# V as the stationary operand in two narrow-head attentions, transposed scores in one of them, and the two sequences of the first phase one half-turn apart

**Profile.** The page is one execution under the profiler, slowest core; times in us unless marked ns, Lnnn a source line. Parts: engine busy times, 40 slices in busy tenths (PEclk is TensorE's granted clock), DMA queues, the critical chain, the costliest instruction groups (busy, mean ns, idle before and its releaser), DMA issues.

```text
span 1776.9 us, 21720 instructions
## 1 busy us (share of the span) xinstructions
PE 1396.5 (79%) x7028; PEld 1068.9 (60%) x7032; DVE 1187.1 (67%) x2672; ACT 591.7 (33%) x1743; POOL 365.0 (21%) x276
## 2 busy tenths in 40 slices
PE   3378873888738887388878999998969687786998
PEld 2245652456524565245657888886756566575887
DVE  6775557756577565775647777778576665756776
ACT  1234432344323443234432222221515142431322
POOL 1020010200102001020034544532020110205441
PEclk9799986899868998689988999997889788887999
DMA  9200000000000000000035111110000000000110
GB/s 317 97 7 1 1 1 0 6 0 0 1 0 6 0 0 1 0 0 0 0 113 132 44 53 44 44 53 1 1 6 0 6 0 6 0 0 27 45 35 24
DMA packets 59358, 47.65 MB, mean 27 GB/s; under 512 B 6896, under 2 KB 56464, under 8 KB 58672
## 3 DMA queue, kind: packets, MB, share of 16 engines
q1 hardware_dynamic: 59312, 47.16, 8.9%
HBM read 46.09 MB, written 1.05 MB: 27 GB/s over the span
## 4 chain that ended last, share of the span: by engine, by line
PE 57%; DVE 20%; issue 17%; ACT 3%; POOL 1%; DMA 0%; DVEq 0%; SPq 0%; POOLq 0%
PE bank L673 47%; PE bank L842 5%; DVE pairs L1326 2%; PE bank L991 2%; PE bank L827 1%; ACT pairs L1057 1%; POOL pairs L615 1%; DVE pairs L1545 1%; DVE pairs L1332 1%; DVE pairs L1320 1%; DVE pairs L1319 1%; ACT pairs L1245 1%; PE bank L698 1%; DVE pairs L1482 1%; DVE pairs L1557 1%
## 5 line engine op out<-in xcount | busy, mean ns | idle before, releaser
L673 PE MATMUL bank<-parts 128*128 128x512 f32 (+1 forms) x2400 | 427.5, 341 | 19.3 <-DVE arena L1671 13.3
L673 PEld LDWEIGHTS bank<-parts 128*128 128x128 f32 x2400 | 375.5, 193 | 71.2 <-DVE arena L1671 14.2
L673 PE MATMUL bank<-pairs 128*128 128x128 f32 (+3 forms) x1600 | 333.2, 349 | 17.6 <-ACT pairs L1057 11.9
L1057 ACT ACTIVATE pairs<-bank 128x512 f32<-128x512 f32 (+4 forms) x264 | 137.5, 538 | 521.5 <-PE bank L673 171.9
L615 POOL TENSOR_TENSOR pairs<-pairs,neg_half 128x1 f32<-128x1 f32 x104 | 62.2, 598 | 1098.7 <-DVE pairs L1327 1098.7
L673 PEld LDWEIGHTS bank<-pairs 128*128 128x128 f32 x1600 | 225.6, 204 | 85.4 <-issue 68.6
L673 PE MATMUL bank<-arena,pairs 128*128 128x512 f32 (+3 forms) x636 | 229.3, 513 | 18.9 <-ACT pairs L1057 9.8
L673 PEld LDWEIGHTS bank<-arena,pairs 128*128 128x128 f32 (+1 forms) x640 | 115.8, 187 | 112.2 <-issue 76.8
L1703 DVE SCALAR_TENSOR_TENSOR x_sb<-bank,arena,x_sb 128x256 f32<-128x256 f32 x400 | 165.8, 476 | 21.0 <-PE bank L673 19.6
L842 PE MATMUL bank<-arena,pairs 128*128 128x256 f32 x512 | 119.9, 382 | 20.1 <-ACT pairs L1057 20.1
L583 POOL TENSOR_TENSOR parts<-arena,ones 128x768 fp32r<-128x768 f32 x50 | 93.5, 1869 | 199.5 <-PE bank L673 192.2
(11 more groups left out here) (157 smaller groups left out, 1736.6 us busy)
## 6 DMA issues: line engine op xcount, KB each, us to landing
arena<-L_ffn_weg SPq DMA_DIRECT2D x32, 128.0 KB, 2.1
arena<-L_ffn_weu SPq DMA_DIRECT2D x32, 128.0 KB, 2.3
arena<-L_ffn_wed SPq DMA_DIRECT2D x32, 128.0 KB, 2.3
arena<-L_ffn_W SPq DMA_DIRECT2D x2, 1024.0 KB, 6.0
arena<-ctx SPq DMA_DIRECT2D x16, 128.0 KB, 2.2
arena<-L_xattn_Wq SPq DMA_DIRECT2D x1, 2048.0 KB, 13.8
arena<-L_xattn_Wo SPq DMA_DIRECT2D x1, 2048.0 KB, 17.5
arena<-L_ffn_wq SPq DMA_DIRECT2D x1, 2048.0 KB, 11.0
```

The lines of the kernel that those rows point to most:

```text
L673: ins = pe.matmul(o, l, r, start=(k == 0), stop=(k == len(pairs) - 1))
L1057: return act.activation(o, src, ACT.Copy, scale=scale)
```

**Timings so far.**

| | us |
|---|---|
| median of three runs | 1778.82 |
| profiled execution: its own time | 1778.84 |
| profiled execution: span | 1776.9 |
| PE busy | 1396.5 (79%) |
| PE weight loads busy | 1068.9 (60%) |
| DVE busy | 1187.1 (67%) |
| ACT busy | 591.7 (33%) |
| POOL busy | 365.0 (21%) |

**Reference program.**

```python
# layer 0: 16 heads of 16, keys and values from the 128 rows of ctx
scores = clip(q @ k.T / 4, -50, 50)          # then -50 throughout for a masked sequence
probs  = softmax(scores); delta = LN(scale * ((probs @ v) @ Wo.T + bo))
# layer 0 ffn: block-quantised input, gelu, block-quantised hidden row
# layer 1: attention with 16 heads of 128 (4 kv heads), then another of the same size, causal, then experts (32, top 4)
# layer 2: 32 query heads of 8 on 8 kv heads, queries and keys from x and ctx
probs  = softmax(q @ k.T / sqrt(8)); y = (probs @ v) @ Wfc.T + bfc
# layer 2 ffn, layer 3 attention (a decayed sum over ctx), experts (16, top 2)
```

**Patch.** In the first attention the exponential is taken from PSUM and clipped afterwards, V (16 columns and a column of ones per head) becomes the stationary operand, so that the output has heads on partitions, and it is copied and transposed back. In the 32-head attention the keys are laid out by group in zero-padded tiles, all queries of a sequence are the moving operand in 512 columns, and the scores come twice: once with queries on partitions for the maxima, and once transposed, with the maxima added by extra rows of the contraction. The exponential then covers 512 columns at a time without a bias, and V with a column of ones is the stationary operand. In phase 1 the back half of one sequence is woven with the front half of the other; the first front half and the last back half stand alone. `PACE` is set anew for the new order.

```diff
-            w.va = w.v[:, 0:16 * 17].rearrange("p (h d) -> p h d", h=16)
+            w.va = w.v.rearrange("p (h d) -> p h d", h=16)
...
-        wq2, wk2, wkx2, wv2, wo2 = take(DC, D), take(DC, 64), take(DC, D), take(DC, 64), take(DC, D)
+        wq2, wk2, wkp2, wv2, wo2 = take(DC, D), take(DC, 64), take(DC, P), take(DC, 64), take(DC, D)
+        wqp2 = take(DC, 4, P)
         bo2 = take(D)
+        kexp = [take(8, P) for _ in range(PAIR)]
         up_q, dn_q = take(DC, 1024, dt=I32), take(8, D, dt=I32)
...
         def staggered(eng, name, front, back):
 
-            with eng.Fori(0, TURNS) as i:
-                weave(name, ("front0", front(i, 0)), ("front1", front(i, 1)))
-                weave(name, ("back0", back(i, 0)), ("back1", back(i, 1)))
+            weave(name, ("front", front(0, 0)))
+            with eng.Fori(0, TURNS - 1) as i:
+                j = (i + 1, -1)
+                weave(name, ("back", back(i, 0)), ("front", front(j, 1)))
+                weave(name, ("back", back(j, 1)), ("front", front((i, 1), 0)))
+            weave(name, ("back", back(TURNS - 1, 0)), ("front", front(TURNS - 1, 1)))
+            weave(name, ("back", back(TURNS - 1, 1)))
 
...
+            for n, t in enumerate((wqp2, wkp2)):
+                pool.memset(t, 0.0).then_inc(s("padded"), 1)
+                pool.wait_ge(s("padded"), n + 1)
             for c in range(DC):
-                pool.tensor_copy(wkx2[:, c, :].rearrange("p (g r d) -> p g r d", g=8, r=4),
-                                 wk2[:, c, :].rearrange("p (g d) -> p g d", g=8).unsqueeze(2).to_broadcast([P, 8, 4, 8]))\
-                    .then_inc(s("wkx2"), 1)
+                pool.tensor_copy(wkp2[:, c, :].rearrange("p (j n) -> p j n", j=4)[:, :, 0:16],
+                                 wk2[:, c, :].rearrange("p (j n) -> p j n", j=4)).then_inc(s("padded"), 1)
+                for r in range(4):
+                    ins = pool.tensor_copy(wqp2[:, c, r, :].rearrange("p (j g d) -> p j g d", j=4, g=4)[:, :, 0:2, :],
+                                           wq2[:, c, :].rearrange("p (j g r d) -> p j g r d", j=4, g=2, r=4)[:, :, :, r, :])
+                ins.then_inc(s("padded"), 1)
...
-                    pe.wait_ge(st("l0x_exp", p), nth(i, 4, j))
-                    for h in range(4 * j, 4 * j + 4):
-                        ins = mm(b[0][:, h * 17:(h + 1) * 17], [(w.big1[:, h * P:(h + 1) * P], w.va[:, h, :])])
+                    pe.wait_ge(st("l0x_clip", p), nth(i, 4, j))
+                    for n in range(4):
+                        h, k = 4 * j + n, j * 512 + n * P
+                        ins = pe.matmul(b[0][32 * n:32 * n + 17, j * P:(j + 1) * P], w.va[:, h, 0:17],
+                                        w.big1[:, k:k + P], start=True, stop=True)
                     if j == 3:
                         ins.then_inc(st("l0x_pv", p), 1)
+                yield
+                pe.wait_ge(st("cross_o", p), nth(i, 1))
+                for j in range(4):
+                    ins = pe.transpose(b[1][:, j * P:(j + 1) * P], w.big2[:, 512 + j * P:512 + (j + 1) * P], ident[:])
+                ins.then_inc(st("cross_back", p), 1)
                 yield
                 turn(i, p, "l0x_o", w.h0, 1)
...
-                pe.wait_ge(s("wkx2"), 2)
+                pe.wait_ge(s("padded"), 6)
                 pe.wait_ge(st("ct", p), of_turn(i, 16, 16 * (TURNS + 1)))
-                for m in range(DC):
-                    ins = mm(b[3][:, m * P:(m + 1) * P],
-                             [(wkx2[:, c, m * P:(m + 1) * P], w.ct[:, c, :]) for c in range(DC)])
-                ins.then_inc(st("cross_k", p), 1)
+                mm(b[3][:, 0:P], [(wkp2[:, c, :], w.ct[:, c, :]) for c in range(DC)]).then_inc(st("cross_k", p), 1)
                 mm(b[2][:, 0:64], [(w.ct[:, c, :], wv2[:, c, :]) for c in range(DC)]).then_inc(st("cross_v", p), 1)
                 yield
                 turn(i, p, "l2x_hn", w.hn, 0)
                 yield
                 pe.wait_ge(st("rows_moved", p), moved_nth(i, "l2x_hn"))
-                for m in range(DC):
-                    ins = mm(b[1][:, m * P:(m + 1) * P],
-                             [(wq2[:, c, m * P:(m + 1) * P], w.hT[:, c, :]) for c in range(DC)])
+                for r in range(4):
+                    ins = mm(b[1][:, r * P:(r + 1) * P], [(wqp2[:, c, r, :], w.hT[:, c, :]) for c in range(DC)])
                 ins.then_inc(st("cross_q", p), 1)
 
-                def scores(u):
-                    if u == 0:
+                for k in range(8):
+                    yield
+                    a, j = k // 4, k % 4
+                    if k == 0:
+                        pe.wait_ge(st("cross_keys", p), nth(i, 1, TURNS))
+                        pe.wait_ge(st("cross_qs", p), nth(i, 1, TURNS))
+                    if k == 2:
                         pe.wait_ge(st("cross_values", p), nth(i, 1, TURNS))
-                        pe.wait_ge(st("cross_qs", p), nth(i, 1, TURNS))
-                    if u >= 2:
-                        pe.wait_ge(st("gqa_exp", p), eighth(i, u - 2))
-                    if u % 4 == 0:
-                        pe.wait_ge(st(f"cross_wide{u // 4}", p), nth(i, 1, TURNS))
-                    big = (w.big0, w.big1)[u // 4]
-                    mm(b[u % 2][:], [(w.qT[:, u // 4, :], big[:, (u % 4) * 512:(u % 4 + 1) * 512])])\
-                        .then_inc(st("gqa_s", p), 1)
-
-                def turn_probs(u):
-                    pe.wait_ge(st("gqa_exp", p), eighth(i, u))
-                    if u >= 1:
-                        pe.wait_ge(st("gqa_pTs", p), eighth(i, u - 1))
+                    if a:
+                        pe.wait_ge(st("gqa_max", p), eighth(i, j))
+                    r, half = j, 4 * a
+                    ins = pe.matmul(b[j][:], w.big2[:, r * P:(r + 1) * P],
+                                    kexp[p][:, half:half + 4, :], start=True, stop=True)
+                    ins.then_inc(st("gqa_s", p), 1)
+                yield
+                pe.wait_ge(st("gqa_max", p), eighth(i, 7))
+                for r in range(4):
+                    ins = pe.transpose(b[0][:, r * P:(r + 1) * P], w.big2[:, 512 + r * P:512 + (r + 1) * P], ident[:])
+                ins.then_inc(st("cross_wide0", p), 1)
+
+                def scores(f):
+                    g = 2 * (f % 4) + f // 4
+                    if f == 0:
+                        pe.wait_ge(st("cross_wide1", p), nth(i, 1, TURNS))
+                    if f >= 2:
+                        pe.wait_ge(st("gqa_exp", p), eighth(i, f - 2))
+                    pe.matmul(b[EXP_BANK[f % 2]][:], kexp[p][:, g, :], w.big2[:, 0:512], start=True, stop=True)\
+                        .then_inc(st("gqa_pT", p), 1)
+
+                def values(f):
+                    pe.wait_ge(st("gqa_exp", p), eighth(i, f))
+                    j = f % 4
+                    g = 2 * j + f // 4
+                    ins = pe.matmul(b[2 + f // 4][32 * j:32 * j + 9, :], w.v[:, g * 32:g * 32 + 9],
+                                    (w.big0, w.big1)[f // 4][:, j * 512:(j + 1) * 512], start=True, stop=True)
+                    if j == 3:
+                        ins.then_inc(st("gqa_pv", p), 1)
+
+                def back(a):
+                    pe.wait_ge(st("cross_o", p), nth(i, 2, TURNS + a))
                     for r in range(4):
-                        k = (u % 2) * 512 + r * P
-                        ins = pe.transpose(b[PT_BANK][:, r * P:(r + 1) * P], w.big2[:, k:k + P], ident[:])
-                    ins.then_inc(st("gqa_pT", p), 1)
-
-                def values(u):
-                    pe.wait_ge(st("gqa_pTs", p), eighth(i, u))
-                    for r in range(4):
-                        h, k = 4 * u + r, 1024 + (u % 2) * 512 + r * P
-                        ins = mm(b[O_BANK][:, h * 8:(h + 1) * 8], [(w.big2[:, k:k + P], w.v[:, u * 8:(u + 1) * 8])])
-                    ins.then_inc(st("gqa_pv", p), 1)
-
-                yield
-                scores(0)
-                scores(1)
-                for u in range(9):
-                    if u < 8:
+                        k = 1024 + a * 512 + r * P
+                        ins = pe.transpose(b[2 + a][:, r * P:(r + 1) * P], w.big2[:, k:k + P], ident[:])
+                    ins.then_inc(st("cross_back", p), 1)
+
+                for f in range(9):
+                    if f < 8:
                         yield
-                        turn_probs(u)
-                    if u + 2 < 8:
+                        scores(f)
+                    if f >= 1:
                         yield
-                        scores(u + 2)
-                    if u >= 1:
+                        values(f - 1)
+                    if f == 5:
                         yield
-                        values(u - 1)
+                        back(0)
+                yield
+                back(1)
                 yield
                 turn(i, p, "l2x_o", w.h0, 0)
...
-                    act.wait_ge(st("l0x_clip", p), nth(i, 4, j))
-
```

(146 more changed lines are left out.)

25 lines of the change are left out of this document (removed).

**Effect.** Run time went up by 1.9%.

The changed kernel takes 1814.15 us (median of four runs, 1808.58 to 1816.1) against 1778.32 us for the kernel before, measured beside it: a ratio of 1.0186, 95% interval 1.0168 to 1.0204. It is slower by 36 us.

A forecast was written before the change was run, and what follows sets the result against it. Neither PE nor VectorE alone was taken to bound phase 1; half-turns ran at PE's 81%, and PE filled most of the 32-head attention. Phase 1 gave 42 us, that attention 12: 1779 - 42 - 12 = 1725 us, range 1672 to 1772.

The forecast's parts named there:

- A woven half-turn: Phase 1, one sequence's back with the other's front: 81 us of PE at 81% last about 100 us; seven make 700.
- The two ends stand alone for 145 us: Phase 1: one lone front, estimated at 65 us of the pair's 99.7, and one lone back, 80 of 122.1.
- The 32-head attention gains 3 us a turn: Phase 2: PE work grows some 7 us a turn, but filled gaps and edges leave 3 us less, 12 in all.
- Relieving ScalarE speeds the stage: 32-head attention: without one-head exponentials and with better overlap, 7 us of PE gaps in 55 us and some edges fill.
- The first attention changes little: Phase 1: value products stay as many; four transposes and a copy come on top; no separate time given.
- The way to a slower kernel: Chains wait: half-turn 107 us, phase 1 894 us, attention pays 7 us a turn: 1814 us; slower by over 0.3%: 0.08.

**Why the prediction was wrong.**

The forecast was 1725 us, 54 us faster. Measured were 1814.15 us, 36 us slower. The main cause of the loss is the 32-head attention of phase 2: put alone into the kernel before, it took 1803.0 us against 1779.8, 23 us more, where 12 us less had been forecast. The second is the static order of phase 1 with its table of modelled times, which alone costs 17 us (1797.0 us), where 42 us less had been forecast. The new first attention gives some of it back: with it and the new 32-head attention in the old order the kernel took 1792.0 us, 11 us less than with the 32-head attention alone. The three add up to 29 us of the 36; the rest is not isolated, and the granted clock of one phase moved the time by as much between kernels (below). By the trace of the changed kernel, 52 of the 89 us between forecast and time lie in phase 1 (42 less forecast, 9.8 more measured) and 37 in phase 2 (12 less forecast, 25.1 more measured).

- **A woven half-turn (the back of one sequence with the front of the other) lasts 100 us, by the 81% that PE reached in the old back half: wrong.** The load was right: 81 us of PE and 71 of VectorE forecast, 80.1 and 69.8 measured. The share of PE was not: 76%, and 106.4 us. The 81% had been read from a stretch with two backs; a front woven in brings chains on VectorE in which PE has nothing, and how much of them is covered depends on where they stand in the orders of the engines. With the front's modelled times 6 us lower and nothing else altered, the kernel took 1781.1 us and its half-turns about 101.1 us (97.94 to 704.69 us holds six), and the first split of expert weights, which follows phase 1, came at 885.18 us. That is 31 us sooner than before the change, and 28 us sooner than with the same attentions in the old order (913.29 us). So most of the gain from the half-turns out of step could be had, 28 of the 42 us forecast; the table of times hid it. With the times 8 us higher the kernel took 1876.3 us. Part of what a wait costs is the granted clock: after PE had been idle for 4.54 us it was 0.50, and eight score records took 5.19 us in place of 3.61.
- **The two ends stand alone for 145 us: too small.** They took 74 and 81 us, 155 together; the 65 us for the lone front was an estimate. Seven half-turns of 106.4 us against eight of 110.9 save 142 us, and the ends cost 155: this is why a half-turn that is shorter by 4.5 us still lengthens phase 1 by some 10 us.
- **The 32-head attention gains 3 us a turn: wrong sign.** It lost 6.3 us a turn (25.1 us over four). The forecast saw that PE filled this stage and that PE's work grew, by 7 us a turn. Counted from the code, at the pitch of the traces, it is 10: 64 records of 512 columns more at 0.43 us (27.5), 128 value records less (13.7), 40 transposes less (4.3), 8 projection records more (0.9). The forecast had left out 24 new transposes (2.6 us) and the wider projections. It then let 7 us of gaps and the edges take it all. PE's idle time in the stage fell only from 9.3 us (62 us from 1226 us on, PE busy for 52.7) to 5.4 us of 68. And it priced a product at 0.86 us throughout: in the alternation of 128-column and 9-column stationary operands a pair took 2.01 us, not 1.72, another 4.6 us for the 16 pairs of a turn. With V on 128 stationary columns (a kernel that leaves out the true result of this attention) a pair took 1.72 us and the kernel 1803.3 us, 11 us less. The Trainium skill, page "TensorEngine Tiling (Array Packing)", section "Key Properties", says that changing the tiling mode, and not just the tile, drains TensorE; the traces agree so far as the next load starts only where the running product ends, with 0.20 and 0.09 us more at the two changes of a pair. PE's busy time of the stage grew by 9.9 us and not by 15, while the mean granted clock rose from 0.83 to 0.92.
- **Relieving ScalarE speeds the stage: hardly.** ScalarE fell from 27.3 to 15.1 us in it and VectorE from 39.7 to 25.5 us, both far from the 62 us of the stage. Over the four turns of phase 2 PE was idle for 10.4 us less and busy for 35.5 us more.
- **The first attention changes little: underrated.** It gained 11 us with the old order. With the new order its new form shortened a half-turn from 108.4 to 106.4 us. Eight records of value products take 0.41 us now, 0.96 us before.
- **The way to a slower kernel was named, and it is what happened.** It had half-turns of 107 us and the 32-head attention's extra PE time unpaid, 1814 us, and was given 8 chances in 100. That it meets the time to the us is in part luck: its phase 1 was 7 us longer (9.8 measured, as the ends took 155 us and not 145) and its attention 28 us (25.1 measured).

Phase 2 has the same instructions in five of the kernels, yet it takes 395.6 us with the old order of phase 1, 402.2 us in the kernel with the 32-head attention alone, 404.2 us in the changed kernel, 408.1 us with the front earlier and 408.0 us with the front later. The first and the fourth, from the first to the last norm:

```profile
1227.18:1622.80 395.62, 318.79 (x1232) 166.61 (x1231) 186.80 (x567) 85.72 (x199) 22.93 (x39) 0.94 0.01 2
```

```profile
1199.19:1607.30 408.11, 332.34 (x1232) 178.85 (x1232) 187.44 (x567) 85.71 (x199) 22.94 (x39) 0.90 0.01 2
```

PE's idle time is nearly the same in all five, 74.2 to 76.8 us. Its busy time makes the difference, from 318.8 us at a mean granted clock of 0.94 to 332.3 us at 0.90. So these 12 us go with the clock. Why the clock differs stays open; each kernel has one trace, and no run here isolates it.

**What to carry to other kernels.**

Before work is moved from busy engines to one that already fills the stage, count its records at their measured pitch; relief elsewhere buys at most the idle time that this engine has there. A utilisation read from one mix of work did not hold for another here: where two chains are interleaved in a static order, the place of the second is a setting to be swept on the chip, as 6 us in a table were worth 33 us of time. Compare a stage of two traces by the busy and the idle time of its limiting engine and by the granted clock, since the same instructions took 12 us longer in phase 2 at a lower clock. And, as these runs suggest, products with a narrow stationary operand should follow each other, not alternate with full-width ones.

**What the runs showed of the hardware.**

- Where 128-column and 9-column stationary operands alternated, each next weight load started behind the running product, which cost 0.29 us for a pair (2.01 us in place of 1.72). A V of 128 columns, at the array's first column each time, was faster than one of 9 at a place of its own, though a load took 0.19 us in place of 0.09; width and place were changed together.
- The granted clock was 0.50 (1.2 GHz) after PE had been idle for 4.54 us, 1.00 where it had not waited, and eight records of 512 columns took 5.19 us in place of 3.61. Phase 2, with the same instructions and PE idle for as long within 3 us, took 395.6 us at a mean clock of 0.94 and 408.1 us at 0.90.
- Products with narrow stationary operands in different groups of 32 columns, one straight after another, overlap. The row of the changed kernel's first attention, and after it that of the kernel before, where the probabilities were stationary:

```profile
653.15 0.41 PE L719 MATMUL bank<-pairs 128*17 128x128 f32 x8
```

```profile
274.77 0.96 PE L673 MATMUL bank<-pairs 128*128 128x17 f32 x8
```

  Eight records take less than half as long, though each now streams 128 columns in place of 17. Eight full-width records that stream 128 columns took 1.06 us in the changed kernel:

```profile
637.99 1.06 PE L659 MATMUL bank<-pairs,arena 128*128 128x128 f32 x8
```

  That tiles at different positions work independently is also stated in the Trainium skill, page "TensorEngine Tiling (Array Packing)", section "Key Properties"; the row agrees. In the 32-head attention the four groups are used too, but never next to each other, and nothing is won.
